# Attention and routing of an early-fusion block in one stage instead of two

### Which function is being tuned?

```python
h = patch_tokens(x)                         # 5 shifted copies, 16x16 patches, layernorm, dense
h = concatenate([h, txt], axis=1)           # 32 images, N = 49 + 32 = 81 tokens, D = 128
h = h + attention(layernorm(h))             # 8 heads of 16
h = h + experts(layernorm(h))               # top 2 of 8 groups, top 2 of 8 experts in each

# attention(x):
q, k, v = split(x @ W_qkv + b_qkv, 3)                    # to heads
dots = einsum('bhid,bhjd->bhij', q, k) * dk ** -0.5
dots = dots * mask                                       # multiplied: masked scores are 0
out_attn = (softmax(dots) @ v) @ W_out + b_out
h_t = p * x_t + q_c * h_(t-1);  x_cema = sum(gamma * h)  # a recurrence over the tokens
return w[0] * out_attn + w[1] * x_cema

# experts(x): g1 gives 8 logits of groups, g2 8 of experts in each group; of both the top 2 and
# their softmax; out = sum over 4 picks of weight * (relu(x @ W1 + b1) @ W2 + b2)
```

### What does the change do?

The blocks of attention and routing become one function. Round t attends to images 4t to 4t+3 and, between their parts, routes the tile of round t-1 (its last third and its stores fall in round t or t+1). Keys, queries and values are made for four images at once. The scores of a pair of heads are a product over the 32 rows of that pair, and no longer over all 128 rows with the other heads zeroed. The mask is negative, so that VectorE takes minima, GpSimd subtracts the lowest, and the exponential has a scale of -1. CEMA is done in blocks of sixteen columns, half before the first round and half in it. The output bias comes through a product with a row of ones. Each four images are stored and read back as a tile when they are done. To make room, the attention's buffers lie where expert weights come later, so most weights are loaded later; the blanking store of the slots is issued ahead of the first round. All loops of the stage are unrolled. Combine uses the new place of the rows.

```diff
+        RUN = CHUNK * N
+        hankel = [carve(w1_sb, RUN * (c + 1), N, [CHUNK, N]) for c in range(CHUNKS)]
+        toeplitz = [carve(w1_sb, RUN * c, N, [CHUNK, N]) for c in range(CHUNKS)]
+        xn = carve(w2_sb, late + 2 * EXPERTS * HID, N, [B, D])
+        prob = [carve(w2_sb, late + HEADS * N * k, N, [HEADS, N]) for k in range(2)]
+        probT = carve(w2_sb, late + HEADS * N * 2, N, [HEADS, N])
...
+        @block.sync
...
+            for g in range(EARLY_W1, GROUPS):
+                fetch_w1(sp, g)
+            sp.wait_ge(q["blank_ok"], 1)
+            sp.dma_start(slots_dram.rearrange("(e p) f -> p e f", p=REGION)[0:PART],
+                         blank[:, :].unsqueeze(1).to_broadcast([PART, GE + 1, SLOT])).then_inc(q["blank_out"], 16)
+            def retile(t):
+                sp.wait_ge(q["r_ok"], QUAD * t + QUAD)
+                sp.dma_start(h1_dram[QUAD * t:QUAD * t + QUAD].rearrange("b n d -> n b d"),
+                             r[:, QUAD * t:QUAD * t + QUAD, :]).then_inc(q["h1_out"], 16)
+                sp.wait_ge(q["h1_out"], 16 * t + 16)
...
+                sp.dma_start(rr(t), mine_t.rearrange("(p c) d -> p c d", c=COLS)).then_inc(q["rr_in"], 16)
+            sp.wait_ge(q["cema_added"], CHUNKS)
+            retile(0)
+            fetch_w2(sp, 0)
+            fetch_w2(sp, 1)
+            retile(1)
...
+        @block.scalar
+            def exponent(i):
+                act.wait_ge(q["s_sub"], i + 1)
+                nc.scalar.activation(prob[i % 2], prob[i % 2], ACT.Exp, scale=-1.0).then_inc(q["p_ok"], 1)
...
+        @block.gpsimd
+            for t in range(QUADS):
+                subtract(QUAD * t + 2)
+                subtract(QUAD * t + 3)
+                if t >= 2:
+                    scatter_ready(t - 2)
+                    scatter(t - 2, range(0, 1))
+                if t + 1 < QUADS:
+                    subtract(QUAD * t + 4)
+                if t >= 1:
+                    root(t - 1)
+                if t >= 2:
+                    scatter(t - 2, range(1, 2))
+                if t + 1 < QUADS:
+                    subtract(QUAD * t + 5)
+                if t >= 2:
+                    scatter(t - 2, range(2, COLS))
...
+        @block.tensor
+            def scores(i):
...
+                for g in range(PAIRS):
+                    at_g = slice(2 * DK * g, 2 * DK * g + 2 * DK)
+                    if g >= 2:
+                        pe.wait_ge(q[f"s_first{g % 2}"], i + 1)
+                    pe.matmul(ps_s[0:N, g % 2, 2 * N * (g // 2):2 * N * (g // 2) + 2 * N],
+                              qT[f % 2][at_g, N * b:N * b + N], kx[f % 2][at_g, :, N * b:N * b + N],
+                              start=(g < 2), stop=(g >= 2), skip_group_check=True
+                              ).then_inc(q[f"s_first{g}" if g < 2 else "s_done"], 1)
...
+        @block.vector
+            for t in range(QUADS):
+                i, s = QUAD * t, t - 1
+                normalise(i)
+                mask_scores(i + 2)
+                minima(i + 2)
+                accumulate(i)
+                if t == 0:
+                    add_cema(2, 1)
+                    add_cema(3, 1)
...
+                if t >= 2:
+                    route_slots(s - 1)
...
+                    route_rest(s - 1)
+                    statistics(s)
...
+                    spread_keys(t + 2)
+                    route_tops(s)
...
+                    route_gates(s)
```

More of the change, by code:

```diff
@@ L1 @@
+import math
 from contextlib import ExitStack
@@ L1060, in shifts @@
                                    op0=ALU.mult, op1=ALU.mult).then_inc(q["shift_ok"], 1)
+HEADS, DK = 8, 16
+HALF = HEADS // 2
+PAIRS = HEADS // 2
+HEAD_AT = [0, 1, 4, 5, 2, 3, 6, 7]
+CHUNK = 16
+CHUNKS = D // CHUNK
+NDIM = 16
+UNROLL = 8
+MINE = 20
+KPAD = 2 * N - 1
 GROUPS, EXPERTS = 8, 8
@@ new lines, in attend_and_route @@
+        on = [carve(w2_sb, late + HEADS * N * 5 + QUAD * N + D * k, N, [D]) for k in range(2)]
+        oT = [carve(w2_sb, late + HEADS * N * 5 + QUAD * N + 2 * D + N * k, D, [N]) for k in range(2)]
+        r = r_home[0:N, :, :]
+        ident = sb("ident_c", [PART, PART])
+        bias = sb("bias", [N, D])
+        ones_row = sb("ones_row", [1, N])
+        mask = sb("mask", [N, N])
+        pair_of = sb("pair_of", [D, 2])
+        head_of = sb("head_of", [D, PAIRS, 2])
+        st = sb("st", [N, B, 6])
@@ new lines, in attend_and_route @@
+        mean = sb("mean", [N, B])
+        gap = sb("gap", [N, B])
+        rstd = sb("rstd_c", [N, B])
+        half = sb("half_c", [PART, B])
+        shift = sb("shift_c", [N, B])
+        halves = ((0, B // 2), (B // 2, B))
+        qT = [sb(f"qT{k}", [D, QUAD * N]) for k in range(2)]
+        vx = [sb(f"vx{k}", [N, QUAD, HEADS, DK + 1]) for k in range(2)]
+        low = [sb(f"low{k}", [N, HEADS]) for k in range(2)]
+        inv = [sb(f"inv{k}", [N, HEADS]) for k in range(2)]
+        blank = sb("blank", [PART, SLOT])
@@ L1120, in route @@
-        xT = [sb(f"xT_d{k}", [D, COLS * ROWS]) for k in range(2)]
+        st_d = sb("st_d", [ROWS, COLS, 6])
+        mv_d = sb("mv_d", [ROWS, COLS, 2])
+        below_d = sb("below_d", [ROWS, COLS])
+        rstd_d = sb("rstd_d", [ROWS, WIDE])
+        shift_d = sb("shift_d", [ROWS, WIDE])
+        xn_d = sb("xn_d", [ROWS, COLS, D])
+        rows = [sb(f"rows{k}", [ROWS, COLS, PICKS, SLOT]) for k in range(ROW_TILES)]
+        xT_d = sb("xT_d", [D, COLS * ROWS])
         place = sb("place", [ROWS, WIDE, PICKS])
@@ new lines, in _ @@
+            sp.wait_ge(q["cema_added"], CHUNKS)
[3 more added lines that the diff above has]
+            retile(1)
+            fetch_w2(sp, 2)
+            fetch_w2(sp, 3)
+            retile(2)
+            fetch_w1(sp, 0)
+            fetch_w1(sp, 1)
+            retile(3)
+            fetch_w1(sp, 2)
+            fetch_w1(sp, 3)
+            retile(4)
+            for g in range(4, EARLY_W1):
+                fetch_w1(sp, g)
+            retile(5)
+            retile(6)
@@ new lines, in _, with reverse, x_out, q_out @@
+            retile(7)
+            for g in range(LATE_W2, GROUPS):
+                fetch_w2(sp, g)
+            sp.wait_ge(q["blank_out"], 16)
+        @block.scalar
+        def _(act):
+            def reverse(c):
+                act.wait_ge(q[f"hankel_in{c % 2}"], 16 * (c // 2 + 1))
+                if c >= 1:
+                    act.wait_ge(q["toeplitz_ok"], c)
+                nc.scalar.copy(toeplitz[c], strided(hankel[c][:, 0, N - 1:N], [[N, CHUNK], [-1, N]])
+                               ).then_inc(q["toeplitz_ok"], 1)
+            def x_out(f):
+                act.wait_ge(q["x_turned"], f + 1)
+                if f >= 1:
+                    act.wait_ge(q["v_done"], f)
+                nc.scalar.copy(xT, F).then_inc(q["xT_ok"], 1)
+            def q_out(f):
+                act.wait_ge(q["q_done"], f + 1)
+                if f >= 2:
+                    act.wait_ge(q["s_done"], 2 * QUAD * (f - 1))
+                nc.scalar.activation(qT[f % 2][:, :], F, ACT.Identity, bias=b_cols[:, 0:1]).then_inc(q["q_ok"], 1)
+            def v_out(f):
+                act.wait_ge(q["v_done"], f + 1)
+                if f >= 2:
+                    act.wait_ge(q["o_done"], QUAD * (f - 1))
+                nc.scalar.copy(vx[f % 2][:, :, :, 0:DK], V.rearrange("p (b h d) -> p b h d", b=QUAD, h=HEADS)
+                               ).then_inc(q["v_ok"], 1)
+            def exponent(i):
+                act.wait_ge(q["s_sub"], i + 1)
+                nc.scalar.activation(prob[i % 2], prob[i % 2], ACT.Exp, scale=-1.0).then_inc(q["p_ok"], 1)
+            def probs_out(i):
+                for hf in range(2):
+                    act.wait_ge(q["p_turned"], 2 * i + 1 + hf)
+                    if i >= 1:
+                        act.wait_ge(q["o_done"], i)
+                    nc.scalar.copy(probT[:, HALF * hf:HALF * hf + HALF, :],
+                                   ps_p[0:N, hf, 0:HALF * N].rearrange("p (h j) -> p h j", h=HALF)
+                                   ).then_inc(q["pT_ok"], 1)
+            def o_out(i):
+                act.wait_ge(q["o_turned"], i + 1)
+                if i >= 2:
+                    act.wait_ge(q["w_done"], i - 1)
+                nc.scalar.copy(oT[i % 2], OT).then_inc(q["oT_ok"], 1)
+            def normalise(s):
+                act.wait_ge(q["d_shift"], s + 1)
+                if s >= 1:
+                    act.wait_ge(q["xd_turned"], s)
+                for c in range(COLS):
+                    w = COLS * s + c
+                    nc.scalar.activation(xn_d[:, c, :], rr(s)[:, c, :], ACT.Identity, bias=shift_d[:, w:w + 1],
+                                         scale=rstd_d[:, w:w + 1]
+                                         ).then_inc(q["x_ok" if c == COLS - 1 else "x_part"], 1)
+            def xd_out(s):
+                act.wait_ge(q["xd_turned"], s + 1)
+                if s >= 1:
+                    act.wait_ge(q["logits"], s)
```

(356 more changed lines are left out.)

958 lines of the change are left out of this document (293 added, 665 removed).

### Where does the old version spend its time?

One profiled execution on the slowest core, in us unless ns is written; L12 is line 12 of the kernel. 1 busy time (PEld: TensorE's weight loads), 2 busy tenths in 40 slices (PEclk: granted clock), 3 DMA queues, 4 the chain that ended last, 5 costly groups with the idle time before them and its releaser, 6 DMA issues. The chain is left out here.

```text
span 688.6 us, 16269 instructions
## 1 busy us (share of the span) xinstructions
PE 434.2 (63%) x3380; PEld 368.5 (54%) x3381; DVE 434.2 (63%) x1437; ACT 271.1 (39%) x776; POOL 340.7 (49%) x400
## 2 busy tenths in 40 slices
PE   0027980199999999914443422109999999998800
PEld 0017970177877878703332321108888888887700
DVE  2147963966766767528897676105777777777618
ACT  0011320255555555403333211006776777776600
POOL 3023533623323233222777777714777777767710
PEclk9998995589999999955555555557999999999955
DMA  8950004805589961050111111102333333332136
GB/s 153 186 112 6 17 24 106 249 23 148 148 210 189 243 170 30 2 155 4 40 43 46 43 43 47 43 25 72 87 83 98 90 98 86 92 82 47 29 149 237
DMA packets 80191, 64.59 MB, mean 94 GB/s; under 512 B 21926, under 2 KB 72511, under 8 KB 80160
## 3 DMA queue, kind: packets, MB, share of 16 engines
q1 hardware_dynamic: 67804, 48.04, 28.6%
q0 software_dynamic: 9472, 11.13, 5.7%
q10 hardware_dynamic: 2884, 5.05, 2.6%
HBM read 45.58 MB, written 22.69 MB: 99 GB/s over the span
## 5 line engine op out<-in xcount | busy, mean ns | idle before, releaser
L1687 POOL DMA_INDIRECT expert_results<-y_e,place_e x144 | 140.2, 974 | 55.0 <-issue 36.9
L1245 POOL DMA_INDIRECT expert_slots<-rows,slot x96 | 94.8, 988 | 38.5 <-issue 26.5
L1735 PE MATMUL ps_ey<-w_sb,hidT_e 128*128 x576 | 98.4, 294 | 6.5 <-issue 2.4
L1725 PE MATMUL ps_eh<-xT_e,w_now 128*128 128x128 f32 x576 | 94.7, 288 | 0.6 <-ACT w_now L1759 0.6
L791 POOL TENSOR_TENSOR prob<-prob,top 81x648 f32<-81x648 f32 x32 | 40.6, 1267 | 107.7 <-DVE top L954 107.7
L1735 PEld LDWEIGHTS ps_ey<-w_sb,hidT_e 128*128 128x128 f32 x576 | 76.0, 192 | 15.9 <-issue 13.2
L1725 PEld LDWEIGHTS ps_eh<-xT_e,w_now 128*128 128x128 f32 x576 | 77.1, 194 | 6.1 <-ACT w_now L1759 1.1
L1781 DVE TENSOR_SCALAR b_now<-b_T 128x2 f32 x144 | 32.8, 228 | 57.5 <-ACT b_T L1743 28.9
L1759 ACT COPY w_now<-w_sb 128x256 f32 x144 | 58.3, 405 | 14.3 <-PE ps_eh L1725 11.7
L1790 DVE TENSOR_SCALAR hidT_e<-ps_eh,b_now 128x128 f32<-128x128 f32 x144 | 50.5, 351 | 9.2 <-PE ps_eh L1725 4.2
L1754 ACT COPY xT_e<-ps_ex 128x128 f32<-128x128 f32 x144 | 38.3, 266 | 39.1 <-PE ps_ex L1719 35.4
(11 more groups left out here) (230 smaller groups left out, 920.6 us busy)
## 6 DMA issues: line engine op xcount, KB each, us to landing
x_e<-expert_slots SPq DMA_DIRECT2D x144, 65.0 KB
w_sb<-in_L_ffn_W_dram SPq DMA_DIRECT2D x8, 1024.0 KB, 9.1
expert_slots<-blank SPq DMA_DIRECT2D x1, 4225.0 KB, 30.6
image<-in_x_dram SPq DMA_DIRECT2D x5, 756.0 KB, 27.4
hankel<-impulse_response SPq DMA_DIRECT2D x8, 410.1 KB
w_sb<-expert_results SPq DMA_DIRECT2D x4, 648.0 KB
w_sb<-expert_results ACTq DMA_DIRECT2D x4, 648.0 KB
expert_results<-y_e,place_e POOLq DMA_INDIRECT x144
```

Source lines behind the costliest of these rows:

```text
L1245: nc.gpsimd.indirect_dma_start(out=slots_dram, out_offset=bass.IndirectOffsetOnAxis(ap=slot[u][:, k, b:b + 1], axis=0), in_=rows[u][:, b, ...
L1687: nc.gpsimd.indirect_dma_start(out=results_dram, out_offset=bass.IndirectOffsetOnAxis(ap=place[u][:, 0:1], axis=0), in_=y[u][:, :], in_off ...
L1725: mm = pe.matmul(ps_h[w][:, half, 0:TILE], w1_now[w][:, D * half:D * half + D], xT[w][:, :], start=True, stop=True)
L1735: mm = pe.matmul(ps_y[v][:, 0:D], hidT[v][:, half, :], w2[:, D * half:D * half + D], start=(half == 0), stop=(half == 1))
```

### How fast was the old version?

| what | value |
|---|---|
| median of 3 runs | 694.26 us (691.32 to 696.05) |
| profiled execution | 690.42 us, span 688.6 us |
| PE, PEld busy | 434.2 us (63%), 368.5 us (54%) |
| DVE, ACT busy | 434.2 us (63%), 271.1 us (39%) |
| POOL busy | 340.7 us (49%) |
| experts' indirect stores L1687 | 144, mean 974 ns |
| routing's indirect stores L1245 | 96, mean 988 ns |
| subtraction L791 | 32, mean 1267 ns |
| score products L853 | 128, mean 466 ns |

### What was expected?

The busiest engine across both overlaid stages was to bound it, at 27 us a round. Loop start 147, rounds 45 + 162, retiling 12 and tail 48 put the experts at 414 us, 49 less: 645 us, 8 in 10 between 615 and 682.

### What happened to the run time?

The kernel now needs 11.3% more time.

The changed kernel takes 772.19 us (770.77 to 773.79, 10 runs), the kernel before 694.15 us beside it: a ratio of 1.1128, interval 1.1094 to 1.1162. It is 11% slower, where 645 us was forecast. The profiled span is 769.7 us, 81.1 more than before.

The account below looks back on a forecast made before the run.

Parts of the forecast that it names:

- 27 had been forecast: Merged rounds: 27 us for four images and a tile, with three engines close and stores standing ahead of subtractions.
- TensorE has about 21 us at full clock: Merged rounds: TensorE, losing the masked 128-row score products, was given about 21 us of work at full clock.
- The rival with the right mechanism: Merged rounds: TensorE waits often and stays at half clock; 40 us a round, about 715 us; slower by over 1%: 0.09.
- some 4 us a round for waits: Merged rounds: VectorE's 23 us was the largest share; stores of up to 5 us ahead of subtractions helped make 27.
- The loop was to start at 147 us: Ahead of the merged rounds: start of the loop near 147 us, then eight rounds, the first two lighter, 45 + 162.
- 23 forecast: VectorE's work in a merged round: about 2.5 us an image, mask and maxima as they were; 23 us a round.
- 20.4 with its gaps between stores: GpSimd's work in a merged round: four subtractions of 1.27 us and twelve stores, 20.4 us.
- The tail: After the rounds: the last tile's routing and two tiles' stores at 15.4 us each, 48 us.
- The stall of 12 us behind the blanking store: First retiling: queues behind the 4 MB blanking store and expert weights, 12 us.
- start at 463 us: Start of the experts: 414 rather than 463 us, the rest staying as it was; 49 us less.

### Why was the prediction wrong?

**The main cause.** TensorE ran at half clock (granted 0.50 of 1.00, so 1.2 and not 2.4 GHz) in the whole merged stage. A round of four images and a tile took 39.0 us; 27 had been forecast. The score products alone are enough to put it there. In the kernel before, with nothing changed but its two 128-row score products an image into four over 32 rows, the attention's clock fell from 1.00 to 0.50 and the kernel went from 697.5 to 795.8 us. With those same four products over 128 rows (zeros in the rest) the clock was 1.00 again for most of the stage and the kernel took 708.7 us. Taken by itself this part costs 98 us, more than the 78 us of the whole change. In the merged kernel, the 128-row products put back alone gave 31 of the 78 us (741.1 for 772.2); what costs the other 47 is shown only in part, below.

**The step that failed: "TensorE has about 21 us at full clock".** The forecast counted the loss of the 128-row score products as pure relief and took the full clock of the attention as given. With products over 32 rows in their place everything around them ran at half clock: the untouched weighing products went from 41.7 to 74.2 us. TensorE's own share of a round became 33.5 us, the largest of all engines. Its work was not misjudged: scaled by the weighing products (41.7/74.2), 33.5 us would be some 19 at full clock, by estimate. What failed is the clock.

**The rival with the right mechanism, and its size.** The forecast named it: TensorE staying at half clock, 40 us a round; any slowdown of over 1% had a chance of 9%. The round was 39.0 us. Its time of 715 us was 57 us low: it spoke of the rounds alone, and the first four images, slowed as well, ended 45 us later than forecast. And it gave waiting as the reason. Waiting is not needed: with the 32-row products alone TensorE was busy 40.00 of 40 us at a clock of 0.50. The Trainium skill, in "TensorE: Matmul & The Clock Gate", section "What's actually happening", says that the gate is set by how busy the engine has been, and it lists a busy engine as one at full clock. These rows differ from it, and the measurement decides: busy in the records does not mean that the clock is granted.

**What else goes with the lost clock.** With the 128-row products back in the merged kernel it still took 741.1 us, at a clock of 0.54 to 0.74. Two things go with that, and no run took away either alone. In the rounds VectorE does a tile's operations ahead of an image's, and TensorE waits up to 5.2 us. In the first four images, with no wait of over 0.6 us near, the clock went from 1.00 to 0.50 while TensorE ran two blocks of the recurrence, sixteen products each over 81 rows and 32 columns; in the kernel before, four such products at a time stood among others at a clock of 1.00. With unread products over 128 rows put into the waits of the rounds, the clock was 0.79 to 0.91 in the fastest execution (723.4 us), and the median time 733.4 us. That speaks for the waits, but the unread products are also more work over 128 rows. The merged kernels have besides a bias product over one row an image (22.8 us of TensorE at half clock), which no run took out. The forecast had allowed only some 4 us a round for waits and nothing for a lost clock.

**The first four images.** The loop was to start at 147 us and its first round to end near 169. It ended at 214.3; before, the fourth image was done at about 149.4 + 3 x 4.73 = 164 us. All eight blocks of the recurrence now stand before or in that round, 128 products of 32 columns that took 36.4 us of TensorE at half clock (22.9 us before, spread over all images), and TensorE was busy 71.9 of 74.3 us. The forecast had moved that work without pricing it on the path. With the 128-row products back the first four images still ended at 202.1 us, at a clock of 0.70 from 140 us on; how much would be left at full clock was not run.

**Terms that held, or did not matter.** VectorE was busy 20.4 us a round (23 forecast) and GpSimd 16.1 (20.4 with its gaps between stores): the work was judged well, and neither was the limit. The tail took 53.9 us (48). The stall of 12 us behind the blanking store did not come: the first tile's store went out at 214.35 us and its reading back at 216.68, when the queue had long been empty (DMA share 0.00 from 180 to 200 us). The experts and what follows took 228.3 us, 227.6 before. The forecast let the experts of the kernel before start at 463 us; the trace has 461.0, a slip of 2 us.

The sum by the traces: first round 45 us later than forecast (214.3 against 169), seven rounds 76 us longer (273.2 against 185 and the 12 of the stall), tail 6: 127 us, which is 541 against 414.

**Is the merge itself worth anything?** From the end of the fourth image to the experts, the kernel before needs 461.0 - 164 = 297 us; the changed one 327; with 128-row products 309; with the waits filled too 290. Each is one profiled execution, and the last is 10 us faster than the median of its kernel, so its 7 us below the kernel before are not clear of the spread: no gain from merging is shown. The 38 us by which its fourth image ends later are not made up; part of them is the recurrence, which the kernel before spread over all images. A merged kernel at full clock throughout was not run, so what it would take stays open.

### What carries over to other kernels?

Before TensorE's products are cut to fewer rows, look at the granted clock of the stretch: the lost clock is paid by all products around them, here 98 us for a part that only took work away. When two stages with different clocks are merged, price the result at the lower one first, and put the slices of the side stage where TensorE does not wait for them. Look at long blocks of narrow products in the same way. Work moved to the front of a loop is on the path until the loop starts.

### What was not expected of the hardware?

- Products over 32 of 128 rows left the clock at 0.50 while TensorE was busy 40.00 of 40 us, stretch after stretch; the same products over 128 rows had 1.00 in two of three such stretches.
- Two more products of 128 rows and 188 columns an image beside the 32-row ones did not raise it: 0.50 throughout, 817.1 us.
- Four 32-row products were 28% cheaper than two over 128 rows of twice the columns at the same half clock (1.75 us an image in the changed kernel, 2.42 us in the kernel with the two put back), but dearer than these two at full clock (1.29 us).
- Narrow products over 81 rows and 32 columns, in blocks of sixteen, went with a fall of the clock from 1.00 to 0.50 while TensorE was busy 2.00 of every 2 us, with no 32-row product in the stream.
- In the kernel before with four score products over 128 rows, the clock stood at 0.50 for some 14 us after a wait of 3.9 us, though TensorE was busy 4.00 of 4 us from 244 to 256 us.
